# A graph network's load phase in another order, and the small scale work behind the first splits

**Trace summary.** The page is one execution under the profiler, slowest core; times in us unless marked ns, Lnnn a source line. Parts: engine busy times, 40 slices in busy tenths (PEclk is TensorE's granted clock), DMA queues, the critical chain, the costliest instruction groups (busy, mean ns, idle before and its releaser), DMA issues.

```text
span 108.1 us, 3040 instructions; the slowest of 8 cores (104.4 to 108.1 us)
## 1 busy us (share of the span) xinstructions
PE 90.0 (83%) x1251; PEld 77.7 (72%) x1251; DVE 61.4 (57%) x226; ACT 39.3 (36%) x81; POOL 19.2 (18%) x43
## 2 busy tenths in 40 slices
PE   0356998897981489999899996999889999999991
PEld 0013778787750289999599882787479999999990
DVE  2356476949889952038989878241238764433221
ACT  6005576645629400000730228265725442210000
POOL 2114322303619900000000201511310000000000
PEclk9999999769999855899999999999999999999999
DMA  2989999400000000000000000000000000001121
GB/s 67 217 272 303 326 349 326 162 0 0 0 6 0 0 0 0 6 0 0 6 3 0 9 0 0 6 0 0 0 3 6 0 6 0 0 6 49 49 55 49
DMA packets 3038, 6.16 MB, mean 57 GB/s; under 512 B 336, under 2 KB 1616, under 8 KB 3024
## 3 DMA queue, kind: packets, MB, share of 16 engines
q1 hardware_dynamic: 3024, 5.97, 18.3%
HBM read 5.44 MB, written 0.52 MB: 55 GB/s over the span
## 4 chain that ended last, share of the span: by engine, by line
PE 45%; DVE 11%; ACT 6%; issue 2%; POOL 1%; DVEq 0%; ACTq 0%
PE psW L490 7%; PE psW L488 6%; PE psW L487 6%; PE psT L487 4%; PE psT L490 4%; PE psT L488 4%; PE psY L490 3%; ACT Zh L308 3%; DVE Zl L721 3%; PE psY L488 3%; PE psY L487 3%; ACT HV L319 2%; DVE bn L633 1%; PE psY L504 1%; PE psY L502 1%
## 5 line engine op out<-in xcount | busy, mean ns | idle before, releaser
L490 PE MATMUL psW<-Zl,ATh 128*128 128x128 f16 x152 | 27.2, 223 | 1.5 <-DVE Zl L721 1.5
L487 PE MATMUL psW<-Zh,ATh 128*128 128x128 f16 x152 | 27.5, 223 | 0.6 <-ACT Zh L308 0.6
L488 PE MATMUL psW<-Zh,ATl 128*128 128x128 f16 x152 | 27.4, 223 | 0.0
L490 PEld LDWEIGHTS psW<-Zl,ATh 128*128 128x128 f16 x152 | 15.2, 100 | 2.2 <-DVE Zl L721 2.2
L487 PEld LDWEIGHTS psW<-Zh,ATh 128*128 128x128 f16 x152 | 15.2, 100 | 1.3 <-ACT Zh L308 0.9
L487 PE MATMUL psT<-Zh,ATh 128*128 128x128 f16 x92 | 16.1, 219 | 0.0
L488 PE MATMUL psT<-Zh,ATl 128*128 128x128 f16 x92 | 16.1, 219 | 0.0
L490 PE MATMUL psT<-Zl,ATh 128*128 128x128 f16 x92 | 16.1, 219 | 0.0
L488 PEld LDWEIGHTS psW<-Zh,ATl 128*128 128x128 f16 x152 | 15.2, 100 | 0.3
L490 PE MATMUL psY<-Zl,ATh 128*128 128x128 f16 x60 | 12.4, 239 | 1.5 <-DVE Zl L721 1.5
L488 PE MATMUL psY<-Zh,ATl 128*128 128x128 f16 x60 | 12.3, 237 | 0.0
(11 more groups left out here) (175 smaller groups left out, 180.8 us busy)
## 6 DMA issues: line engine op xcount, KB each, us to landing
A<-in_adj_dram SPq DMA_DIRECT2D x8, 512.0 KB, 10.8
x_in<-in_x_dram SPq DMA_DIRECT2D x2, 256.0 KB, 4.1
out_dram<-result SPq DMA_DIRECT2D x8, 64.0 KB, 1.6
w_in<-in_L_gnn_weight_dram SPq DMA_DIRECT2D x1, 448.0 KB, 14.5
w_in<-in_L_gnn_Ws_dram SPq DMA_DIRECT2D x1, 192.0 KB, 3.7
bias_b<-in_L_gnn_bias_dram SPq DMA_DIRECT2D x1, 64.0 KB, 14.0
```

The lines of the kernel that those rows point to most:

```text
L487: nc.tensor.matmul(y_tile(p, t), h, z[:, k, :], start=first, stop=False)
L488: nc.tensor.matmul(y_tile(p, t), l, z[:, k, :], start=False, stop=False)
L490: last = nc.tensor.matmul(y_tile(p, t), h, zl[:, k, :], start=False, stop=(k == M - 1 and (p != 2 or t % 2 == 1)))
```

**Timings so far.**

| what | us |
|---|---|
| time, median of 3 runs (range) | 109.54 (109.24 to 109.71) |
| the profiled execution: its time | 109.77 |
| its span on the slowest core (core 0) | 108.1 |
| its span on core 1, read below | 105.3 |
| TensorE busy, core 0 | 90.0 |
| VectorE busy, core 0 | 61.4 |
| ScalarE busy, core 0 | 39.3 |
| GpSimd busy, core 0 | 19.2 |

**Task.**

```python
# x (8, 1024, 128), adj (1024, 1024), all f32
h = jnp.maximum(_layernorm(x, axis=-1), 0.0)
x = x + _L0_gnn_ref(h, adj, Ws, bias)       # L = -D^-1/2 (adj - diag) D^-1/2
                                            # Tx1 = L h, Tx2 = 2 L Tx1 - h; sum of Tx_k Ws[k], + bias
h = jnp.maximum(_layernorm(x, axis=-1), 0.0)
x = x + _L1_gnn_ref(h, adj, adj, weight_1)  # h, adj h, adj^2 h, adj^3 h (twice), each times its weight
return x
```

**Modification.** On VectorE the load phase has a new order: the first block's scale comes ahead of the normalisation's factors, four blocks have the first quarter of their low part as an instruction of its own between the maximum and the scale of another block, and the last four blocks have their scales found in pairs. ScalarE and TensorE are reordered to match, and more matmuls of zeros stand at TensorE's front. Two of ScalarE's four copies of HW stand ahead of the first state. VectorE's eight low splits of the first state follow right on zw0, ahead of the scale instructions that stood between them. GpSimd's sums (w1, xb and R0) wait for all eight splits instead of for zw0.

```diff
--- before.py
+++ after.py
-BATCHES = ((0, 1), (2,), (3,), (4,), (5,), (6,), (7,), (8,))
+BATCHES = ((0, 1), (2,), (3,), (4,), (5, 6), (7, 8))
...
-            pool.wait_ge(z_scale, 1)
+            pool.wait_ge(z_lo, M)
             pool.wait_ge(w1_landed, 16)
             nc.gpsimd.tensor_tensor(wcat[1][:, 0:3, :], wcat[1][:, 0:3, :], wcat[1][:, 4:7, :], ALU.add).then_inc(w1_ready, 1)
...
+            def g_to_sbuf(a):
+                act.wait_ge(g_done, (a + 1) * Q)
+                nc.scalar.activation(G[:, a * Q:(a + 1) * Q, :].rearrange("p t f -> p (t f)"), psW[a][:, :],
+                                     ACT.Copy).then_inc(g_copied, 1)
...
-            normalise(0, x_in, tiles(0))
             adjacency_hi(0)
+            normalise(0, x_in, tiles(0)[:3])
+            adjacency_hi(1)
+            normalise(0, x_in, tiles(0)[3:])
+            adjacency_hi(2)
             transposed(0, psW[2])
-            adjacency_hi(1)
+            adjacency_hi(3)
             transposed(1, psW[3])
-            for r in range(2, M):
-                adjacency_hi(r)
-            for a in range(2):
-                act.wait_ge(g_done, (a + 1) * Q)
-                nc.scalar.activation(G[:, a * Q:(a + 1) * Q, :].rearrange("p t f -> p (t f)"), psW[a][:, :],
-                                     ACT.Copy).then_inc(g_copied, 1)
+            adjacency_hi(4)
+            adjacency_hi(5)
+            g_to_sbuf(0)
+            adjacency_hi(6)
+            adjacency_hi(7)
+            g_to_sbuf(1)
+            hw_to_sbuf(0)
+            hw_to_sbuf(1)
...
-            for i in range(Q):
-                hw_to_sbuf(i)
+            hw_to_sbuf(2)
+            hw_to_sbuf(3)
...
-            keep_clock_up(psT[1], 2)
+            keep_clock_up(psW[0], 6)
             pe.wait_ge(w0_ready, 2)
             gram_of([wcat[0][:, i, :] for i in range(NB[0])], gram_bank(0)).then_inc(gram, 1)
-            keep_clock_up(psT[1], 2)
-            gram_and_total(0, psT[1], 1)
-            gram_and_total(1, psT[0], 1)
+            keep_clock_up(psW[0], 7)
+            adjacency_gram(0)
+            keep_clock_up(psW[0], 1)
+            batch_total(0)
+            keep_clock_up(psW[0], 4)
+            adjacency_gram(1)
+            keep_clock_up(psW[0], 1)
+            batch_total(1)
+            keep_clock_up(psW[0], 2)
+            adjacency_gram(2)
+            keep_clock_up(psW[0], 2)
+            batch_total(2)
             pe.wait_ge(xn_act, Q)
             norm_transposes(0, psW[2])
...
+            adjacency_gram(5)
+            keep_clock_up(psW[0], 1)
             batch_total(4)
-            adjacency_gram(5)
-            keep_clock_up(psT[0], 1)
             split_degrees(2)
-            batch_total(5)
+            adjacency_gram(6)
             for t in tiles(0):
                 first_products(t)
-            adjacency_gram(6)
+            adjacency_gram(7)
             split_degrees(3)
-            batch_total(6)
-            adjacency_gram(7)
-            keep_clock_up(psT[0], 1)
-            batch_total(7)
+            batch_total(5)
             split_degrees(4)
             for t in tiles(1):
                 first_products(t)
+            second_products(0)
             split_degrees(5)
-            second_products(0)
+            second_products(1)
             split_degrees(6)
-            second_products(1)
             split_degrees(7)
             second_products(2)
...
+            def adjacency_lo_head(r):
+
+                dve.wait_ge(at_hi, r + 1)
+                nc.vector.scalar_tensor_tensor(ATl[:, r, 0:2, :], A32[:, r, 0:2, :], scale[:, slot(r):slot(r) + 1],
+                                               ATh[:, r, 0:2, :], ALU.mult, ALU.subtract)
...
-            norm_factors(0, slice(0, M))
             batch_maximum(0)
             batch_scale(0)
+            norm_factors(0, slice(0, M))
             batch_maximum(1)
             batch_scale(1)
             adjacency_lo(0)
             batch_maximum(2)
+            adjacency_lo_head(1)
             batch_scale(2)
-            adjacency_lo(1)
+            adjacency_lo(1, slice(2, M))
             batch_maximum(3)
+            adjacency_lo_head(2)
+            batch_scale(3)
+            adjacency_lo(2, slice(2, M))
             batch_maximum(4)
-            batch_scale(3)
-            adjacency_lo(2)
+            adjacency_lo_head(3)
             batch_scale(4)
+            adjacency_lo(3, slice(2, M))
+            adjacency_lo(4)
             batch_maximum(5)
-            adjacency_lo(3)
-            batch_scale(5)
-            batch_maximum(6)
-            adjacency_lo(4)
-            batch_scale(6)
-            batch_maximum(7)
-            adjacency_lo(5)
-            dve.wait_ge(dve_step, batch_scale(7))
+            adjacency_lo_head(5)
+            dve.wait_ge(dve_step, batch_scale(5))
+            adjacency_lo(5, slice(2, M))
...
             nc.vector.tensor_scalar(zw0[:, :], dinv[:, :], frinv[:, :], k0[:, :], ALU.mult, ALU.mult).then_inc(z_scale, 1)
+            for k in range(M):
+                dve.wait_ge(z_hi, z_ready(0, k))
+                split_lo(0, k, G[:, k, :], zw0[:, k:k + 1])
             n_c0 = step(nc.vector.tensor_scalar(c0[:, :], frinv[:, :], k0[:, :], None, ALU.mult))
...
-            for k in range(M):
-                dve.wait_ge(z_hi, z_ready(0, k))
-                split_lo(0, k, G[:, k, :], zw0[:, k:k + 1])
             dve.wait_ge(dve_step, n_alpha)
```

More of the change, by code:

```diff
@@ L512, in _ @@
             pe.wait_ge(consts, 5)
[L513 to L517, removed]
-            keep_clock_up(psT[1], 2)
+            keep_clock_up(psW[0], 6)
             pe.wait_ge(w0_ready, 2)
             gram_of([wcat[0][:, i, :] for i in range(NB[0])], gram_bank(0)).then_inc(gram, 1)
-            keep_clock_up(psT[1], 2)
-            gram_and_total(0, psT[1], 1)
-            gram_and_total(1, psT[0], 1)
+            keep_clock_up(psW[0], 7)
[10 more added lines that the diff above has]
+            batch_total(2)
             pe.wait_ge(xn_act, Q)
             norm_transposes(0, psW[2])
-            gram_and_total(2, psT[1], 1)
+            adjacency_gram(3)
+            split_degrees(0)
+            adjacency_gram(4)
+            batch_total(3)
             pe.wait_ge(xn_pool, Q)
             norm_transposes(1, psW[3])
[L530 to L533, removed]
             split_degrees(1)
+            adjacency_gram(5)
+            keep_clock_up(psW[0], 1)
             batch_total(4)
-            adjacency_gram(5)
-            keep_clock_up(psT[0], 1)
             split_degrees(2)
-            batch_total(5)
+            adjacency_gram(6)
             for t in tiles(0):
                 first_products(t)
-            adjacency_gram(6)
+            adjacency_gram(7)
             split_degrees(3)
-            batch_total(6)
-            adjacency_gram(7)
-            keep_clock_up(psT[0], 1)
-            batch_total(7)
+            batch_total(5)
             split_degrees(4)
@@ L702, in batch_scale, with adjacency_lo @@
                 return n
-            def adjacency_lo(r):
+            def adjacency_lo_head(r):
                 dve.wait_ge(at_hi, r + 1)
-                ks = slice(0, M)
+                nc.vector.scalar_tensor_tensor(ATl[:, r, 0:2, :], A32[:, r, 0:2, :], scale[:, slot(r):slot(r) + 1],
+                                               ATh[:, r, 0:2, :], ALU.mult, ALU.subtract)
+            def adjacency_lo(r, ks=slice(0, M)):
+                dve.wait_ge(at_hi, r + 1)
                 if r == M - 1:
@@ L741, in _ @@
             batch_maximum(2)
+            adjacency_lo_head(1)
             batch_scale(2)
-            adjacency_lo(1)
+            adjacency_lo(1, slice(2, M))
             batch_maximum(3)
+            adjacency_lo_head(2)
+            batch_scale(3)
+            adjacency_lo(2, slice(2, M))
             batch_maximum(4)
-            batch_scale(3)
-            adjacency_lo(2)
+            adjacency_lo_head(3)
             batch_scale(4)
+            adjacency_lo(3, slice(2, M))
+            adjacency_lo(4)
             batch_maximum(5)
-            adjacency_lo(3)
-            batch_scale(5)
-            batch_maximum(6)
-            adjacency_lo(4)
-            batch_scale(6)
-            batch_maximum(7)
-            adjacency_lo(5)
-            dve.wait_ge(dve_step, batch_scale(7))
+            adjacency_lo_head(5)
+            dve.wait_ge(dve_step, batch_scale(5))
+            adjacency_lo(5, slice(2, M))
             n_back = step(nc.vector.tensor_scalar(back[:, :].bitcast(I32), gpow[:, :].bitcast(I32),
                                                   float((2 * BIAS - SCALE_FIELD - PART_LOG) * ONE_ULP), None, ALU.add))
+            dve.wait_ge(scaled, len(BATCHES))
             nc.vector.tensor_scalar(k0[:, :], scale[:, 0:1], 1 / 4, 2.0 ** 40, ALU.mult, ALU.min)
```

**Predicted.** Where the change matters most, the prediction took VectorE to bound the kernel. Its terms, 109.5 - 6.0 - 0.7 + 0.8, summed to 103.6 us; it said 103.8 us, range 102.6 to 105.9 us.

**After the run.** New time over old: 0.9388, so faster.

The changed kernel takes 103.08 us (median of 4 runs, 102.14 to 103.48) against 109.62 us for the kernel before; the ratio is 0.9388 with a 95% interval of 0.931 to 0.9467. In the profiled execution, 103.48 us, the slowest core spans 101.8 us and core 1 98.5 us (105.3 us before).

A forecast was written before the change was run, and what follows sets the result against it.

The forecast's parts named there:

- The large term: First state, tiles 0 and 1: splits right behind the scale, ahead of GpSimd's sums, end these tiles 6.0 us earlier.
- The picture behind it: First state's low splits: VectorE runs at half pace beside GpSimd's sums, 0.66 us a split against 0.31 us with GpSimd silent.
- The load phase, 0.7 us off: Load phase: two sets of maximum and scale leave VectorE's full queue, 0.6 us a set, less added split heads: 0.7 us off.
- free fill: Zero matmuls on TensorE: they fill waits for blocks and should cost nothing.
- The stall of 0.8 us given back: After the splits: GpSimd's sums, about 33.5 to 39.5 us, run over scale instructions, first sums and bound chain, costing 0.8 us.
- The way to a slower time: Bound chain under GpSimd's sums starves TensorE; clock halves over six remaining tiles, 8.1 us more, giving 110.3 us; slower: chance 0.03.

**Why the prediction was right.**

The main cause of the gain is that GpSimd's five sums ran over VectorE's instructions for the first state and held them up, and that TensorE waited for these. With nothing changed but that those sums wait for the eight low splits, the kernel took 104.18 us instead of 109.61 us, and the time from the first state's scale to the maximum of w1's gram, in the middle of product 0, fell from 13.92 to 7.90 us as a mean over the cores; the whole change has 7.69 us. TensorE's clock was the smaller part: in the kernel before with matmuls of zeros in TensorE's gap ahead of the splits it stayed up, and the same time was 13.34 us; with five of these matmuls that ran behind the last wait taken off (1.1 us), I estimate at most some 1.7 us of the 6.23 us for the clock.

- The forecast was 103.8 us in a range of 102.6 to 105.9 us; 103.08 us was measured.
- The large term, 6.0 us for the end of tiles 0 and 1, was right: 5.96 us on core 1 (9.93 to 3.97 us from the scale on), and 6.23 us as a mean over the cores, up to w1's gram. Its parts held as well: eight splits in 2.39 us (2.5 us forecast) and matmuls 0.056 us apart at the granted clock of 1.00.
- The picture behind it, VectorE "at half pace" beside GpSimd, was wrong. The mean of 0.66 us was three splits of 1.35 to 1.42 us, each standing until a sum had ended, and five of 0.34 us. It made no difference to this term, since the change lets no split meet a sum. It did for a part of the change: with the splits moved up alone and the sums left in place, I expected 2 to 3.5 us, and the kernel took 108.92 us, ratio 0.992, since five splits met a sum in place of three.
- The load phase, 0.7 us off by two sets of maximum and scale instructions less, was wrong: with the load phase's new order alone the kernel took 109.34 us, ratio 0.9981 (0.9929 to 1.0032). The term took VectorE's queue as full. It wasn't: on core 1 VectorE stood 3.4 us for grams between 8 and 29 us, and the last block's gram comes no earlier with fewer instructions ahead of it, at 22.07 us after and 22.16 us before as means over the cores. Left out was also that the blocks of a pair wait for one scale: from the last block's gram to the scale of the first state it is 8.97 us after and 8.31 us before, and in it and just before it VectorE now waits 0.56 us for high parts that ScalarE can't start sooner. What the rest goes to is open.
- The zero matmuls were called free fill. They cost nothing that shows, but they do something: with the old number of them at the front the changed kernel took 104.4 us, ratio 0.9594 in place of 0.9388. In its profiled execution TensorE stayed at half pace through the load phase on two cores, where the first state's scale came at 33.80 and 33.63 us (32.67 us on the latest core of the changed kernel), and these two set the time.
- The stall of 0.8 us given back, for the chain of small instructions on VectorE that leads to the next scale and now lies under GpSimd's sums, was wrong: it is 0. The sums do hold three small instructions up, 0.80, 1.12 and 0.87 us; but TensorE has its state by then. VectorE's sums of product 0 read one operand from PSUM and pass untouched (rows below). From w1's maximum to the end it is 61.44 us before and after, as means.

The two wrong terms, -0.7 and +0.8 us, cancelled each other by luck; the large term alone gives 109.5 - 6.0 = 103.5 us. The way to a slower time, that the small instructions under GpSimd's sums starve TensorE and the clock halves over the remaining tiles, did not come: the granted clock is 1.00 from 33 to 39 us on all eight cores. The 110.3 us named for it is also not the sum of the forecast's terms, which is 103.6 + 8.1 = 111.7 us.

**What to carry to other kernels.**

When VectorE instructions of one shape have a mean well over their usual time, look at them one by one beside GpSimd's rows: if long ones end where GpSimd's end, what they cost is a wait, and one changed wait on GpSimd may be worth more than any order on VectorE. Put GpSimd's sums over a stretch in which VectorE reads one operand from PSUM, the memory that TensorE writes, or in which nobody waits for it. Fewer small instructions on VectorE in a load phase need not gain anything: here the new order, with two sets less, brought nothing that can be told from zero (109.34 us against 109.61 us).

**What the runs showed of the hardware.**

What is held up goes by the operands more than by the size. Core 1 of the changed kernel, VectorE, in narrow windows, while GpSimd's sums run from 32.58 to 38.49 us without a break:

```profile
32.74 0.14 DVE L688 TENSOR_SCALAR c0inv<-c 128x1 int32<-128x1 int32 x1
32.80 0.80 DVE L816 TENSOR_TENSOR dr<-drho,rinv 128x8 f32<-128x8 f32 x1
33.63 0.16 DVE L818 TENSOR_REDUCE squares<-dr 128x1 f32<-128x8 f32 x1
33.71 1.12 DVE L820 SCALAR_TENSOR_TENSOR alpha<-dinv,c0inv,back 128x8 f32<-128x8 f32 x1
34.86 0.35 DVE L828 SCALAR_TENSOR_TENSOR R<-psY,alpha,HW 128x128 f32<-128x128 f32 x1
...
37.65 0.87 DVE L844 TENSOR_SCALAR bcolp<-bcols 128x5 int32<-128x5 int32 x1
```

Two SBUF tensors: 0.80 and 1.12 us. One in PSUM and one in SBUF, sixteen times as large: 0.35 us. One input, 128x1 or a reduction: 0.14 and 0.16 us. An exception I had not expected is L844, one SBUF input of 128x5, which took 0.87 us and ended with the last sum (38.52 and 38.49 us); it took 0.17 us before, when GpSimd was silent. The Trainium skill, "SBUF — State Buffer", section "SBUF: two separate sides", names VectorE operations in a 2-port perf mode beside those with two SBUF inputs as the ones that contend with GpSimd for a shared pair of ports; whether L844 ran in one, no row says.

The wait goes the other way too. In the kernel before, core 1, a select of GpSimd that took 0.29 us elsewhere met a VectorE split with two SBUF inputs that had started first and ran from 26.61 to 27.78 us; the select took 1.14 us and ended at 27.94 us:

```profile
26.80 1.14 POOL L221 TENSOR_SCALAR_AFFINE_SELECT AZh<-ATh 128x128 f16<-128x128 f16 x1
27.89 0.29 POOL L221 TENSOR_SCALAR_AFFINE_SELECT AZl<-ATl 128x128 f16<-128x128 f16 x1
```
